# Two cast tables and two gathers for W1 and W3 of a routed expert layer

**Profile.** The page is one execution under the profiler, slowest core; times in us unless marked ns, Lnnn a source line. Parts: engine busy times, 40 slices in busy tenths (PEclk is TensorE's granted clock), DMA queues, the critical chain, the costliest instruction groups (busy, mean ns, idle before and its releaser), DMA issues.

```text
span 875.4 us, 16699 instructions; the slowest of 8 cores (836.8 to 875.4 us)
## 1 busy us (share of the span) xinstructions
PE 720.5 (82%) x6036; PEld 424.1 (48%) x6036; DVE 393.0 (45%) x762; ACT 247.9 (28%) x508; POOL 266.9 (30%) x304
## 2 busy tenths in 40 slices
PE   1467899999799999898887598659889879878983
PEld 1233333334445444444775476547667667653331
DVE  5865734437655476321232133213332333344877
ACT  2567413354442421112232122112222222220000
POOL 0570000000010300042454255435554555314540
PEclk9879999999999999999899899889999999999997
DMA  8999999999979999988669998992792797977997
GB/s 261 261 154 107 110 117 110 105 111 122 145 109 171 140 135 116 110 210 204 155 213 252 209 248 211 266 193 89 234 240 86 222 254 242 231 170 261 304 305 306
DMA packets 54127, 163.92 MB, mean 187 GB/s; under 512 B 19817, under 2 KB 19945, under 8 KB 49440
## 3 DMA queue, kind: packets, MB, share of 16 engines
q0 software_dynamic: 39136, 115.45, 73.4%
q1 hardware_dynamic: 10368, 33.25, 10.5%
q10 hardware_dynamic: 4544, 14.16, 4.4%
HBM read 328.50 MB, written 66.58 MB: 451 GB/s over the span
## 4 chain that ended last, share of the span: by engine, by line
PE 56%; DMA 20%; issue 9%; DVE 8%; POOL 3%; ACT 3%; another core or an unknown queue 0%; DVEq 0%; SPq 0%; ACTq 0%; POOLq 0%
PE psA L539 8%; PE psB L539 7%; DMA warena<-w,hbuf 6%; DMA fmA<-y_dr,hbuf 5%; PE psG L539 4%; DMA fmA<-w,hbuf 4%; DMA warena<-w13b,hbuf 3%; PE psC L551 3%; PE psH L539 3%; PE psD L539 3%; PE psD L552 3%; PE psE L558 3%; PE psF L689 2%; PE psF L551 2%; DMA biasf<-biases 2%
## 5 line engine op out<-in xcount | busy, mean ns | idle before, releaser
L539 PE MATMUL psB<-hbuf,warena 128*128 128x128 bf16 x992 | 64.9, 223 | 13.0 <-issue 7.9
L407 POOL DMA_DIRECT2D warena<-sw x2 | 1.1, 548 | 223.7 <-PE psE L558 223.7
L539 PEld LDWEIGHTS psB<-hbuf,warena 128*128 128x128 bf16 x992 | 59.5, 100 | 19.3 <-issue 17.0
L426 POOL DMA_INDIRECT stage<-ln_dr,hbuf x24 | 24.1, 1006 | 108.8 <-DVE hbuf L1435 58.7
L499 POOL DMA_INDIRECT fmA<-y_dr,hbuf x32 | 33.7, 1053 | 54.9 <-DVE xres L1473 22.5
L1045 ACT COPY hbuf<-psE 128x1024 bf16<-128x1024 bf16 x47 | 48.3, 1027 | 2.2 <-PE psE L558 1.8
L539 PE MATMUL psA<-hbuf,warena 128*128 128x128 bf16 x512 | 35.3, 234 | 13.7 <-DMA warena<-w13b,hbuf 12.2
L558 PE MATMUL psE<-idbf,stage 128*128 128x128 bf16 x304 | 27.1, 235 | 22.8 <-DVE stage L1124 20.9
L1458 DVE SCALAR_TENSOR_TENSOR hbuf<-psB,hbuf 128x128 bf16<-128x128 f32 x32 | 9.8, 347 | 78.2 <-PE psB L539 55.3
L432 POOL DMA_INDIRECT warena<-w_bf,hbuf x31 | 30.6, 988 | 44.6 <-PE psB L539 13.4
L539 PEld LDWEIGHTS psA<-hbuf,warena 128*128 128x128 bf16 x512 | 33.8, 106 | 18.6 <-issue 16.2
(11 more groups left out here) (386 smaller groups left out, 1763.8 us busy)
## 6 DMA issues: line engine op xcount, KB each, us to landing
w_bf<-w13a POOLq DMA_DIRECT2D x64, 448.0 KB, 77.8
y_dr<-hbuf SPq DMA_DIRECT2D x16, 512.0 KB
y_dr<-pPT SPq DMA_DIRECT2D x16, 512.0 KB
out<-xres ACTq DMA_DIRECT2D x16, 512.0 KB, 9.4
y_dr<-scr SPq DMA_DIRECT2D x15, 512.0 KB
warena<-sw POOLq DMA_DIRECT2D x3, 2048.0 KB, 16.9
xres<-x_in SPq DMA_DIRECT2D x4, 1024.0 KB, 25.3
xres<-x_in ACTq DMA_DIRECT2D x3, 1024.0 KB, 18.8
```

The lines of the kernel that those rows point to most:

```text
L426: e.indirect_dma_start(out=xg[s % NX], out_offset=None, in_=ln2_dr, in_offset=bass.IndirectOffsetOnAxis(ap=gidx[:, b:b + 1], axis=0), boun ...
L539: m = e.matmul(ps, l, r, start=first and i == 0, stop=final and i == n - 1)
```

**Starting point.**

| what | value |
|---|---|
| time, median of 3 runs | 873.86 us (871.48 to 878.63) |
| the profiled execution | 877.19 us |
| its span, slowest core (core 1) | 875.4 us |
| spans of the 8 cores | 836.8 to 875.4 us |
| mean granted TensorE clock, core 1 | 0.955 |
| TensorE busy | 720.5 us (82%) |
| GpSimd busy | 266.9 us (30%) |
| chain that ended last: PE, DMA, issue | 56%, 20%, 9% |
| DMA queue 0 (GpSimd's transfers) | 115.45 MB, 73.4% of 16 engines' span |

**Reference program.**

```python
logits = xf @ gate_w.T
scores = sigmoid(logits)
_, topk_idx = top_k(logits + expert_bias, 2)
...
for e in range(16):
    h = silu(xf @ w1[e].T + b1[e]) * (xf @ w3[e].T + b3[e])   # w1, w3: 512 x 1024
    y = y + gatew[:, e:e + 1] * (h @ w2[e].T + b2[e])         # w2: 1024 x 512
hs = silu(xf @ sw1.T + sb1) * (xf @ sw3.T + sb3)
y = y + hs @ sw2.T + sb2
```

**Modification.** The bf16 table becomes two, one for W1 (4096 columns) and one for the first 3072 columns of W3; both are still filled by four transfers per expert. The gather of W1 has a semaphore of its own, and so have the two of W3. The gather of W1 for block s+3 is issued after half 0 of block s, ahead of the token gather. TensorE waits for W1 ahead of half 0 and for W3 ahead of half 1.

```diff
-    w13_bf = nc.dram_tensor("w13_bf", [NE * 128, AHEAD], BF16, kind="Internal").ap()
+    w1_bf = nc.dram_tensor("w1_bf", [NE * 128, 4096], BF16, kind="Internal").ap()
+    w3_bf = nc.dram_tensor("w3_bf", [NE * 128, AHEAD - 4096], BF16, kind="Internal").ap()
...
         def cast_ahead(x):
-            for c0 in range(0, AHEAD, AHEAD // AHEAD_DMAS):
-                c1 = c0 + AHEAD // AHEAD_DMAS
-                e.dma_start(out=w13_bf[x * 128:(x + 1) * 128, c0:c1], in_=W["w13a"][x * 128:(x + 1) * 128, c0:c1]
+            rows = slice(x * 128, (x + 1) * 128)
+            for c0 in range(0, 4096, 2048):
+                e.dma_start(out=w1_bf[rows, c0:c0 + 2048], in_=W["w13a"][rows, c0:c0 + 2048]
+                            ).then_inc(landed("ahead"), 16)
+            for c0 in range(0, AHEAD - 4096, 1536):
+                e.dma_start(out=w3_bf[rows, c0:c0 + 1536], in_=W["w13a"][rows, 4096 + c0:5632 + c0]
                             ).then_inc(landed("ahead"), 16)
...
-        def gather_hidden(s):
+        def gather_w1(s):
             b, lane = block_of(s), s % LANES
-            e.indirect_dma_start(out=W13[lane][:, 0:AHEAD], out_offset=None, in_=w13_bf,
+            e.indirect_dma_start(out=W13[lane][:, 0:4096], out_offset=None, in_=w1_bf,
                                  in_offset=bass.IndirectOffsetOnAxis(ap=widx[:, b:b + 1], axis=0),
-                                 bounds_check=lim, oob_is_err=False).then_inc(landed(f"w13_{lane}"), 16)
+                                 bounds_check=lim, oob_is_err=False).then_inc(landed(f"w1_{lane}"), 16)
+
+        def gather_w3(s):
+            b, lane = block_of(s), s % LANES
+            e.indirect_dma_start(out=W13[lane][:, 4096:AHEAD], out_offset=None, in_=w3_bf,
+                                 in_offset=bass.IndirectOffsetOnAxis(ap=widx[:, b:b + 1], axis=0),
+                                 bounds_check=lim, oob_is_err=False).then_inc(landed(f"w3_{lane}"), 16)
             e.indirect_dma_start(out=W13[lane][:, AHEAD:8192], out_offset=None, in_=W["w13b"],
                                  in_offset=bass.IndirectOffsetOnAxis(ap=widx[:, b:b + 1], axis=0),
-                                 bounds_check=lim, oob_is_err=False).then_inc(landed(f"w13_{lane}"), 16)
+                                 bounds_check=lim, oob_is_err=False).then_inc(landed(f"w3_{lane}"), 16)
...
         for s in range(NBLK):
+            if s + LANES < NBLK:
+                e.wait_ge(*pe.of("bh", s, 0))
+                gather_w1(s + LANES)
             if s + 5 < NBLK:
                 e.wait_ge(*pe.of("btr", s + 1))
                 gather_x(s + 5)
             if s + LANES < NBLK:
                 e.wait_ge(*pe.of("bh", s, 1))
-                gather_hidden(s + LANES)
+                gather_w3(s + LANES)
             if 1 <= s and s - 1 + LANES < NBLK:
                 e.wait_ge(*pe.of("by", s - 1))
                 gather_output(s - 1 + LANES)
...
             if w == 0:
-                e.wait_ge(landed(f"w13_{s % LANES}"), 32 * (s // LANES + 1))
+                e.wait_ge(landed(f"w1_{s % LANES}"), 16 * (s // LANES + 1))
                 e.wait_ge(*act.of("xtev", s))
                 if s >= 2:
                     e.wait_ge(*dve.of("hm", s - 2, 3))
-            elif s >= 1:
-                e.wait_ge(*act.of("bsi", s - 1, 3))
+            else:
+                e.wait_ge(landed(f"w3_{s % LANES}"), 32 * (s // LANES + 1))
+                if s >= 1:
+                    e.wait_ge(*act.of("bsi", s - 1, 3))
```

More of the change, by code:

```diff
@@ L455, in gpsimd_program @@
         e.wait_ge(*pe.of("sh3", 0, 3, 3))
-        gather_hidden(0)
+        gather_w1(0)
+        gather_w3(0)
         gather_output(0)
@@ L464, in gpsimd_program @@
         e.wait_ge(*pe.of("sh3", 1, 1, 3))
-        gather_hidden(1)
+        gather_w1(1)
+        gather_w3(1)
         e.wait_ge(*pe.of("sh3", 1, 2, 3))
@@ L468, in gpsimd_program @@
         e.wait_ge(*pe.of("sh3", 1, 3, 3))
-        gather_hidden(2)
+        gather_w1(2)
+        gather_w3(2)
         gather_output(2)
```

**Estimate beforehand.** In the loop over 47 routed blocks TensorE sets the pace while an expert stays, transfers where experts change. Five bursts times 2 us take 10 us off, the added gather fits on GpSimd: 864 us, a gain of 1.1%, range 854 to 875.

**Outcome.** The kernel now needs 4.3% more time.

The changed kernel took 926.9 us (median of 4 runs, 907.67 to 964.95), the kernel before 876.25 us beside it (4 runs, 871.48 to 898.07). In some executions, whatever the kernel, a die or a pair of cores takes some per cent longer at a lower clock; ratios leave these out, and here the ratio is 1.043, 95% interval 1.037 to 1.050: 4.3% slower. In the profiled execution the slowest core spanned 913.5 us.

A forecast was written before the change was run, and what follows sets the result against it.

The forecast's parts named there:

- the cost of the added gather: GpSimd in the routed loop: one more gather per block, 0.99 us and 0.27 us before the next; fits with little room.
- the sum: GpSimd per block: five gathers take 6.3 us where four took 5.0, against a block of 6.98 us.
- Starting W1 earlier and running the first half ahead of W3: Expert changes in the routed loop: at most 2.2 to 2.5 us per burst; five bursts times 2 us, 10 us off.
- That a burst often ends with W2: Expert changes: work done ahead of W3 only lengthens the wait for W2, so the two gains don't add up fully.
- The way named for the other side: GpSimd falls behind TensorE, losing 0.3 us in each of 47 blocks: about 888 us; slower by over 1% had chance 0.12.

**Why the prediction was wrong.**

The prediction was 864 us, a gain of 1.1%, within 854 to 875 us; the changed kernel was 4.3% slower.

**The main cause is the fifth indirect gather per block.** The change makes two gathers of one, 47 times. On one of the two dies, this more than doubles the holes in TensorE's stream of matmuls, idle stretches of mostly 0.3 to 1.3 us for which the profile names no releaser (summed per core from 411 to 850 us): 25 to 38 us per core with four gathers, 61 to 80 us in the changed kernel. The kernel before with nothing added but a gather that fetches no row had 53.1 and 71.5 us of them on two cores, against 20.6 and 36.1 us without it (85.6 and 95.0 us on two that took over 20 us longer than elsewhere when traced), and took 934 us (ratio to the kernel before 1.055, interval 1.036 to 1.074). The changed kernel with the old order of work put back took 917 us. With a plain 2 KB transfer in the gather's place on GpSimd, the same number of packets and increments, the ratio was 1.005. So it is neither the tables, nor the earlier gather, nor the bytes, nor the mere number of transfers, packets or increments, but one more indirect gather per block. The changed kernel with a gather taken out, W3 being cast ahead in full, had 22.7 and 30.3 us of holes on two cores, but 55.7 and 61.3 us on two that took 35 us and more longer than in two other executions, and 906 us, as the larger cast delayed what stands ahead of the loop: it supports the cause on two cores and leaves the other two unexplained. What it is about the gather was not separated: its form, its 1.00 us of GpSimd against the plain transfer's 0.55 us, or that its increments went to a semaphore for which TensorE waits.

**The step that failed** is the cost of the added gather. It was priced as time on GpSimd alone: five gathers take 6.3 us, a block 6.98 us, it fits, hence nothing on the path. The issue time was right (0.99 us each) and the conclusion was not: an empty gather more per block brought TensorE 32 and 35 us more of holes on the two cores that can be compared, on one die. What the holes do to a core shows on core 7, whose die was free of them in the first trace of before (836.8 us) and full of them in the changed kernel (913.5 us), 76.7 us more:

| core 7, us | before | after | difference |
|---|---|---|---|
| holes of TensorE, 411 to 850 us | 0.5 | 79.6 | +79.1 |
| TensorE busy, whole span | 709.6 | 749.4 | +39.8 |
| waits for W1, W3, W2, 411 to 850 us | 39.9 | 0.0 | -39.9 |

The three rows make +79.0 us. The busy time grew for the same 6036 matmuls. In part that is the clock, which fell from 0.955 to 0.935 over the span, and from 0.96 to 0.89 between 410 and 500 us: 43 us more at the lower level, by these means, cost at most half of that, an estimate. What makes up the rest no run separates. The waits for weights vanished, as a TensorE that lags leaves the transfers more time: the holes are paid for in part by waits that were there already. In the kernel before, this hid them. Its holes, 33 us on the core that was read, stood in the page as part of "issue", 9% of the chain, and were passed over as belonging to no cause. One of them stood inside the very block that the sum used, the one of 6.98 us from 585.41 to 592.39 us (chain that ended last: start us, us, what):

```profile
589.43 1.07 issue
```

Where holes are absent, on core 7 of the kernel before and core 3 of the changed one, the transposes of successive blocks start 5.75 us apart in the median. Five gathers of 1.26 us don't fit into that: on core 3 of the changed kernel 204 of the 223 gathers in the loop go out within 0.5 us of the end of the one before, and GpSimd catches up only where experts change. So "it fits" was wrong too, on the die without holes.

**What the change was to gain came on the die without holes, and hardly on the one that sets the time.** Starting W1 earlier and running the first half ahead of W3 was to give 10 us on the slowest core, which waited for W1 and W3 for 23.3 us in five waits and for W2 for 8.2 us in four (the prediction counts the longest, 19.6 and 5.0 us). Two kernels on one chip, both with five gathers and two tables, one in the old order and one in the new (with the table of outputs declared first, which moved nothing else that was seen), differ by 12 us on the die free of holes: the mean over cores 0 to 3 of each core's median is 867.0 us in the old order (3 runs) and 855.1 us in the new (2 runs). For the kernel before it is 857.4 us (5 runs). So even there the two tables and the fifth gather took about 10 us and the order gave 12 us back, net 2 us. The empty fifth gather, with one table, took 11 us on the free die of its chip (867.1 against 856.0 us); that it does so because GpSimd can't keep the pace of 5.75 us fits, and was not tested. On the other die the three means are 905.6, 902.7 and 869.5 us: the tables and the gather take 36 us and the order gives 3 us, as there are few waits for weights left to shorten. The metric is the slowest core, so it sees that die alone, and there the gain of 10 us was sized at three times what came.

**That a burst often ends with W2**, so that work done ahead of W3 is followed by a longer wait for W2, held. In the same pair of kernels, on the free die, the waits for W1 and W3 fell from 53.9 to 30.5 us per core and those for W2 rose from 4.5 to 19.1 us (means of cores 0 to 3, 411 to 850 us). On core 3 of the changed kernel TensorE waits 28.4 us for W2 (11.1, 6.4, 5.9 and 5.0 us) and 10.7 us for W1 and W3.

**The way named for the other side**, GpSimd falling behind for 888 us, had the sign and not the mechanism on the die that sets the time. On the slow core GpSimd waited for TensorE (waits of GpSimd on core 7 of the changed kernel, 410 to 775 us: us in total, times, longest us):

```profile
POOL warena L436 <- PE psE L574: 30.1, 9, 12.8
...
POOL fmA L436 <- PE psE L574: 18.1, 8, 2.9
```

12.8 us of that is the wait ahead of the first gather; the rest shows an engine that is ready when TensorE is late. The 1.3 us added per block of GpSimd was not what the blocks grew by.

Three rival readings fell too. The first was that the tables' place or row length matters: two tables with the fifth gather 1.046, one table with an empty fifth gather 1.055. The second was that the stores of the outputs, which are near the holes in time, bring them: with half their bytes the holes stayed at 64.0 to 73.7 us. The third was that TensorE runs out of instructions, which come to it by transfers as well. The traffic for instructions is 51 packets and 0.84 MB on the slow core, against 50 packets and 0.82 MB on core 3 of the same execution, which has 0.3 us of holes. The Trainium skill, page "Runtime: NRT & Kernel Launch", section "Instruction fetch mechanics", says that an engine's instructions are refilled in blocks of 16 KiB, 256 instructions, while it runs; the 0.84 MB in 51 packets agree. Between 411 and 777 us there are 28 such packets on the slow core and 32 on core 3, and 123 holes against one: the refills take place about as often on both dies, and the holes on one only.

What stays open is how a gather reaches TensorE. The Trainium skill, page "DMA: Bandwidth & Descriptors", section "SWDGE vs HWDGE vs iDMA", puts plain and indirect transfers of GpSimd on the same software path; here the two differ all the same in what they cost, 0.55 us to issue with the holes left alone against 1.00 us with the holes doubled.

The traces hold one more pointer. Count as a row the indirect gathers that follow each other on GpSimd within 0.5 us, and give each hole between 411 and 777 us to the row that began last. On the four cores with holes this gives, for the kernel before in its first trace and for the changed kernel with the old order put back (rows, rows with a hole, holes per row; one row of six is left out):

| gathers in the row | four per block | five per block |
|---|---|---|
| 1 | 92, 5, 0.02 us | 60, 5, 0.02 us |
| 2 | 15, 0, 0 us | 5, 0, 0 us |
| 3 | 72, 56, 0.49 us | 5, 2, 0.46 us |
| 4 | 92, 83, 0.90 us | 69, 63, 1.13 us |
| 5 | 1, 1, 1.2 us | 96, 94, 1.88 us |

Holes come with rows of three and more, and grow with the row; the fifth gather makes five of four. With the plain transfer, which goes out between the token gather and the three others, most rows are of three (142 rows, 0.57 us each). On the die without holes rows of up to 104 gathers bring at most 0.3 us. This is a pattern of the traces and not an experiment: a kernel with the same gathers spaced apart would test it, and was not run. Nor was one that varied the gather's number of rows, or where its indices lie.

**What to carry to other kernels.**

Splitting a transfer to wait for its parts one by one is worth what overlaps (12 us here on cores that wait for transfers, 3 us on those that don't), but the added issue has to be priced on every engine, not only on the one that issues it; an empty copy of the instruction, added to the old kernel, prices it. Set it beside the block at its shortest, not beside one that contains a wait (5.75 and 6.98 us here). Compare the cores of both dies before reading the slowest one: what only one die shows is missed or blamed on the wrong thing by a look at one core. And a share of the chain that has no named releaser ("issue", 9% here) is a cost like any other, which a change can double.

**What the runs showed of the hardware.**

- TensorE has holes of mostly 0.3 to 1.3 us in the middle of matmuls that wait for nothing, on one die of a chip only, at most 2 us in all on a core of the other. The die was that of cores 0 to 3 in three kernels on one chip, and that of cores 4 to 7 in three kernels on another and two on a third. On the third, as on the others, it is the longer die of the kernel before.
- Their sum goes with the number of indirect gathers: 17 to 42 us per core at four per block in the four traces of three kernels, 53 to 95 us at five in five kernels. A fourth kernel of four gathers had 23 and 30 us on two cores, and 56 and 61 us on two that took 35 us and more longer than in two other executions. Most holes come with rows of three and more gathers issued back to back.
- The trace of a core with holes also holds fewer records of semaphore updates: 6,383 on core 7 against 9,188 on core 3 of the changed kernel. Holes and missing records come on the same die in every trace. Whether one brings the other, and whether the recording has a part in the holes, no run here tells.
- A gather whose rows are all skipped still takes 1.00 us to issue, moves 32 packets, and costs about as much in holes as one that fetches.
